# Nine dense tiles for ten in a four-layer graph kernel, with masks in halves and a second bank for the last rows

**Profiler page.** How to read it: one execution, slowest core, us unless ns; L and a number is a source line. 1 busy time by engine, 2 the same in 40 slices (tenths; PEclk the granted TensorE clock), 3 DMA queues, 4 the chain that set the end, 5 groups by cost and what they waited for, 6 DMA issues and landing times.

```text
span 1352.4 us, 15117 instructions
## 1 busy us (share of the span) xinstructions
PE 715.4 (53%) x4092; PEld 519.9 (38%) x4092; DVE 946.5 (70%) x2725; ACT 730.4 (54%) x1540; POOL 922.0 (68%) x973
## 2 busy tenths in 40 slices
PE   0000000000000034797798864899999759999983
PEld 0000000000000023465566663477676635677773
DVE  6798869887750532586777766788888736677764
ACT  7444333432030244566666673688888647777772
POOL 1677777777776774777666553777777657777776
PEclk9999999999999999998989996899999869999996
DMA  8988877873138531745454142333332334434321
GB/s 282 333 274 269 278 251 239 280 260 112 45 117 245 112 108 31 247 164 199 147 201 157 38 135 62 109 116 113 87 116 52 110 98 116 116 85 116 83 54 43
DMA packets 101103, 202.90 MB, mean 150 GB/s; under 512 B 17844, under 2 KB 47544, under 8 KB 95896
## 3 DMA queue, kind: packets, MB, share of 16 engines
q1 hardware_dynamic: 68920, 116.41, 25.1%
q0 software_dynamic: 32096, 85.49, 23.2%
HBM read 175.07 MB, written 26.76 MB: 149 GB/s over the span
## 4 chain that ended last, share of the span: by engine, by line
POOL 26%; PE 21%; DVE 18%; issue 15%; DMA 9%; ACT 7%; SPq 2%; POOLq 0%; DVEq 0%; ACTq 0%
POOL adj_groups L663 11%; POOL work L602 8%; PE ps_acc L899 6%; DMA work<-table,early_slots 5%; PE ps_big L872 4%; DVE rows L1389 3%; DVE work L1691 3%; PE ps_big L887 3%; POOL work L642 3%; POOL sorted_rows L612 2%; PE ps_big L865 2%; ACT work L1145 2%; POOL out_dram L631 2%; DVE work L1632 2%; DVE work L1683 2%
## 5 line engine op out<-in xcount | busy, mean ns | idle before, releaser
L663 POOL DMA_INDIRECT adj_groups<-table,rows x486 | 461.9, 950 | 185.7 <-issue 146.4
L602 POOL DMA_INDIRECT work<-table,early_slots x256 | 246.2, 962 | 119.0 <-issue 111.8
L899 PE MATMUL ps_acc<-hs_rows,pT 128*128 128x128 f32 x1920 | 262.4, 281 | 15.3 <-DVE u_s L1710 12.1
L899 PEld LDWEIGHTS ps_acc<-hs_rows,pT 128*128 128x128 f32 x1920 | 241.0, 197 | 18.8 <-issue 18.7
L1632 DVE CUSTOM_DVE_ANT_0 work<-ps_big,adj_groups 128x512 f32<-128x512 f32 x240 | 164.6, 687 | 94.9 <-ACT adj_groups L1138 72.7
L1043 ACT ACTIVATE hT<-adj_groups,minus_half 128x4096 bf16<-128x4096 int32 x32 | 118.7, 3708 | 170.5 <-DMA adj_groups<-in_adj_dram 170.5
L1153 ACT ACTIVATE pT<-ps_big 128x512 f32<-128x512 f32 x240 | 143.0, 596 | 125.0 <-PE ps_acc L899 119.1
L1350 DVE FIND_INDEX8 found_at<-ones,adj_groups 128x8 uint32<-128x520 int32 x256 | 176.4, 691 | 0.0
L887 PEld LDWEIGHTS ps_big<-ident,work 128*128 128x128 f32 x960 | 122.6, 144 | 97.2 <-ACT pT L1153 45.6
L720 PE MATMUL ps_big<-onehot_b,before_b 128*128 128x400 bf16 x2 | 0.8, 514 | 293.0 <-DVE onehot_b L1420 293.0
L887 PE MATMUL ps_big<-ident,work 128*128 128x128 f32 x960 | 148.3, 278 | 0.0
(11 more groups left out here) (223 smaller groups left out, 1369.5 us busy)
## 6 DMA issues: line engine op xcount, KB each, us to landing
adj_groups<-in_adj_dram SPq DMA_DIRECT2D x32, 2048.0 KB, 9.5
adj_groups<-mask SPq DMA_DIRECT2D x20, 1024.0 KB
mask<-adj_groups SPq DMA_DIRECT2D x10, 1024.0 KB, 4.2
adj_groups<-table,rows POOLq DMA_INDIRECT x486
hs_rows<-table SPq DMA_DIRECT2D x12, 512.0 KB, 6.4
work<-table,early_slots POOLq DMA_INDIRECT x256
rows<-sorted_rows SPq DMA_DIRECT2D x1, 2304.0 KB, 16.2
rows<-in_x_dram SPq DMA_DIRECT2D x4, 512.0 KB, 6.1
```

The costliest lines, as they stand in the source:

```text
L602: pool.indirect_dma_start(early_rows[:, b, k, :], None, tables[0], bass.IndirectOffsetOnAxis(ap=early_slots[:, b, k:k + 1], axis=0))\
L663: pool.indirect_dma_start(gathered[k % 3][:, s * width:(s + 1) * width], None, tables[layer], bass.IndirectOffsetOnAxis(ap=rows[:, t, s:s ...
L899: mm = pe.matmul(ps_acc[:, 0:D], pT[:, g % 2, b * P:(b + 1) * P], hs[:, j, :], start=(j == 0), stop=(j == T - 1))
```

**Starting point.**

| what | before |
|---|---|
| time, median of 3 runs | 1352.88 us (1351.35 to 1354.49) |
| the profiled execution, its time and its span | 1354.2 us, 1352.4 us |
| TensorE busy | 715.4 us (53%) |
| VectorE busy | 946.5 us (70%) |
| ScalarE busy | 730.4 us (54%) |
| GpSimd busy | 922.0 us (68%) |
| slot gathers of layers 1 to 3 (L663) | 486, 461.9 us busy |
| early gathers of layer 0 (L602) | 256, 246.2 us busy |
| largest shares of the chain that ended last | GpSimd 26%, TensorE 21%, VectorE 18%, issue 15% |

**Task.**

```python
h = relu(layernorm(x)); x = x + where(has_neighbour, max over neighbours of h, 0)       # layer 0
h = relu(layernorm(x)); s = (h@Wq) @ (h@Wk).T - (1 - (adj > 0)) * 1e6                   # layer 1
x = x + relu(relu(softmax(s) @ (h@Wv) @ W1 + b1) @ W2 + b2)
h = relu(layernorm(x)); e = leaky_relu((h * W[0]) @ h.T + b[0]); e = e where adj == 1   # layer 2
x = x + softmax(e) @ h                       # (heads 1 to 3 are for adj == 2, 3, 4)
h = relu(layernorm(x)); g = h @ W; e = leaky_relu(g@a1 [:, None] + g@a2 [None, :])      # layer 3
x = x + elu(softmax(e where adj > 0) @ g)
```

**Modification.**

- Tile 8 becomes sparse: 9 dense tiles for 10, so 72 chunks for 80 in each of three layers, one mask fewer, and 23 sparse tiles for 22.
- `RUNS` is tightened in tiles 3, 5, 7, 19 and 27, by one slot each. With tile 8's ten slots, a layer's gathers go from 162 to 170 (3 x 8 more); the late gathers of layer 0 go from 56 to 53.
- A mask is made by two instructions of 2048 columns, at steps 8n-5 and 8n-3, in place of one of 4096 at 8n-4; VectorE waits for each half where it uses it. The gather of a mask goes from step 8n-11 to 8n-10.
- Rows that finish after the last chunk put their last product of layer 1 into a free bank of `ps_big`, so that the next row's hidden product doesn't wait for `ps_f`.
- SyncE loads adjacency tile 0 ahead of the weights, tile 1 behind them and tile 2 when h is complete; the four stores of the first table go from SyncE's queue to ScalarE's, each right behind its part of h.

```diff
-RUNS = [(0, 23), (1, 15), (2, 13), (4, 12), (6, 11), (8, 10), (10, 9), (16, 8), (20, 7), (24, 6), (28, 5), (30, 4)]
+RUNS = [(0, 23), (1, 15), (2, 13), (3, 12), (5, 11), (7, 10), (10, 9), (16, 8), (19, 7), (24, 6), (27, 5), (30, 4)]
...
-HEAD = 9
+HEAD = 8
...
+    def late(self, f):
+        return self.finish[f] >= self.chunks
...
+        def delta_bank(f):
+            return ps_big[:, 0, 0:D] if plan.late(f) else ps_f[:, 0:D]
...
         @block.sync
         def _(sp):
+            def load_adj(t):
...
             for q in range(4):
                 sp.dma_start(xs[:, q * T // 4:(q + 1) * T // 4, :], ...).then_inc(x_in[q], 16)
+            load_adj(0)
             for dst, src in ((wq, Wq), (wk, Wk), (wv, Wv), (w1, W1), (w2, W2), (w3, W3)):
                 sp.dma_start(dst[:, :], src).then_inc(weights_in, 16)
...
-            for t in range(3):
-                load_adj(t)
-
             sp.wait_ge(pad_row_ready, 1)
             for layer in range(LAYERS):
                 sp.dma_start(tables[layer][0:1, :], table_pad[:, 0:widths[layer]]).then_inc(pads_in, 16)
-            for first in range(0, T, T // 4):
-                end = first + T // 4
-                sp.wait_ge(table0_ready, end)
-                sp.dma_start(table0[:, first:end, :], hs[:, first:end, :]).then_inc(tables_in, 16)
+            load_adj(1)
+            sp.wait_ge(table0_ready, T)
+            load_adj(2)
...
@@ gpsimd
-                        if layer == 1 and (g + 11) % 8 == 0 and 3 <= (g + 11) // 8 < ND:
-                            gather_mask((g + 11) // 8)
+                        if layer == 1 and (g + 10) % 8 == 0 and 3 <= (g + 10) // 8 < ND:
+                            gather_mask((g + 10) // 8)
...
@@ tensor, hidden_product and delta_product
-                            pe.wait_ge(delta_used, f)
+                            pe.wait_ge(*((hid_copied2, f) if plan.late(f - 1) else (delta_used, f)))
                         pe.matmul(ps_f[:, 0:P], w_v1[:, :], uT_s[:, f % 4, :], start=True, stop=True).then_inc(hid_ready2, 1)
...
                             pe.wait_ge(hid_copied2, f + 1)
-                            pe.matmul(ps_f[:, 0:D], hid_s[:, f % 4, :], w2[:, :], start=True, stop=True)\
+                            if plan.late(f):
+                                pe.wait_ge(s_used, CHUNKS)
+                                pe.wait_ge(delta_used, f)
+                            pe.matmul(delta_bank(f), hid_s[:, f % 4, :], w2[:, :], start=True, stop=True)\
                                 .then_inc(delta_ready2, 1)
...
@@ scalar
                     act.activation(hs[:, t, :], xs[:, t, :], ACT.Relu, ...).then_inc(table0_ready, 1)
+                act.wait_ge(table0_ready, (q + 1) * T // 4)
+                act.dma_start(table0[:, part, :], hs[:, part, :]).then_inc(tables_in, 16)
...
-                    act.activation(masks[n % 2], landing, ACT.Copy, bias=-big, scale=big).then_inc(mask_made, 1)
+                    for half in halves:
+                        part = slice(half * N // 2, (half + 1) * N // 2)
+                        act.activation(masks[n % 2][:, part], landing[:, part], ACT.Copy, bias=-big, scale=big)\
+                            .then_inc(mask_made, 1)
...
-                            if (g + 4) % 8 == 0 and 2 <= (g + 4) // 8 <= ND:
-                                make_mask((g + 4) // 8)
+                            for half, ahead in ((0, 5), (1, 3)):
+                                if (g + ahead) % 8 == 0 and 2 <= (g + ahead) // 8 <= ND:
+                                    make_mask((g + ahead) // 8, (half,))
...
@@ vector, chunk_scores and update
-                            if c == 0:
-                                dve.wait_ge(mask_made, n + 1)
+                            if c % 4 == 0:
+                                dve.wait_ge(mask_made, 2 * n + c // 4 + 1)
...
-                        dve.tensor_tensor(sum_d[:, :], ps_f[:, 0:D], b2_rows[:, :], ALU.add).then_inc(delta_used, 1)
+                        dve.tensor_tensor(sum_d[:, :], delta_bank(f), b2_rows[:, :], ALU.add).then_inc(delta_used, 1)
```

More of the change, by code:

```diff
@@ L452, in build @@
         heads = [0, 1, HEADS, 1]
+        table0 = tables[0][1:N + 1, :].rearrange("(t p) d -> p t d", p=P)
         @block.sync
         def _(sp):
+            def load_adj(t):
+                sp.dma_start(adj_groups[:, t % 3, :, 0:GROUP], adj[t * P:(t + 1) * P, :].rearrange("p (g w) -> p g w", w=GROUP))\
+                    .then_inc(scan_in[t % 3], 16)
             for q in range(4):
                 sp.dma_start(xs[:, q * T // 4:(q + 1) * T // 4, :], x_rows[:, q * T // 4:(q + 1) * T // 4, :]).then_inc(x_in[q], 16)
+            load_adj(0)
             for dst, src in ((wq, Wq), (wk, Wk), (wv, Wv), (w1, W1), (w2, W2), (w3, W3)):
@@ L466, in _ @@
             sp.dma_start(w0_rows[:, :], W2h[0, :].partition_broadcast(P)).then_inc(weights_in, 16)
-            def load_adj(t):
-                sp.dma_start(adj_groups[:, t % 3, :, 0:GROUP], adj[t * P:(t + 1) * P, :].rearrange("p (g w) -> p g w", w=GROUP))\
-                    .then_inc(scan_in[t % 3], 16)
-            for t in range(3):
-                load_adj(t)
             sp.wait_ge(pad_row_ready, 1)
@@ L477, in _ @@
                 sp.dma_start(tables[layer][0:1, :], table_pad[:, 0:widths[layer]]).then_inc(pads_in, 16)
-            table0 = tables[0][1:N + 1, :].rearrange("(t p) d -> p t d", p=P)
-            for first in range(0, T, T // 4):
-                end = first + T // 4
-                sp.wait_ge(table0_ready, end)
-                sp.dma_start(table0[:, first:end, :], hs[:, first:end, :]).then_inc(tables_in, 16)
+            load_adj(1)
+            sp.wait_ge(table0_ready, T)
+            load_adj(2)
             for t in range(3, T):
@@ L527, in sparse @@
                         for n in range(ND):
-                            sp.wait_ge(mask_made, n + 1 if n < ND - 1 else ND + 1)
+                            sp.wait_ge(mask_made, 2 * (n + 1 if n < ND - 1 else ND + 1))
                             b = n % 2 if n < ND - 1 else ND % 2
@@ L621, in gather_mask @@
                     else:
-                        pool.wait_ge(mask_made, n)
+                        pool.wait_ge(mask_made, 2 * n)
                     node = bass.IndirectOffsetOnAxis(ap=node0[:, plan.dense[n]:plan.dense[n] + 1], axis=0)
@@ L867, in dense_scores @@
                         if layer == 2 and g == 0:
+                            pe.wait_ge(delta_used, T)
                             pe.wait_ge(rowT_copied, LONGER + ND)
@@ L1099, in first_row, with make_mask @@
                                        ps_big[:, 1, 0:rest * P].rearrange("p (t d) -> p t d", d=D), ACT.Copy).then_inc(q_copied, 1)
-                def make_mask(n):
-                    if n < ND:
+                def make_mask(n, halves=(0, 1)):
+                    if n < ND and 0 in halves:
                         act.wait_ge(landing_in, 16 * (n + 1))
-                    if n >= 2:
+                    if n >= 2 and 0 in halves:
                         act.wait_ge(s_used, 8 * (n - 1))
```

**Predicted.** Limits were taken stage by stage, with GpSimd's gather issue bounding layers 2 and 3. Start -7, late layer 0 -2, layer 1 -15, layer 2 +4 and layer 3 +10 sum to -10: 1343 us, range 1329 to 1358.

**Outcome.** New time over old: 0.9896, so faster.

The kernel after takes 1338.59 us (median of 4 runs, 1336.42 to 1340.22) against 1352.22 us before in the same runs: a ratio of 0.9896, 95% interval 0.9876 to 0.9915, so 1.0% faster. The profiled execution's span goes from 1352.4 to 1336.3 us.

The account below looks back on a forecast made before the run.

Parts of the forecast that it names:

- The signs of all stages: Whole kernel: start and early gathers, late layer 0 and layer 1 get shorter; layers 2 and 3 get longer.
- fewer chunks: Layer 1: eight fewer chunks of 14 matmuls, at 2.8 us each, are -22 us.
- Layer 1, forecast -15: Layer 1: saved chunks, less added gathers, with the second bank and half masks helping, sum to -15 us.
- GpSimd's added gathers: Layer 1: GpSimd has 8 more gathers, with only 35 us of waits for used buffers to take them from.
- the shorter tail: Layer 1's last 23 us, TensorE busy for 11: the second bank shortens this; no size of its own.
- ease the lumps: Layer 1: half masks ease ScalarE's lumps; no size of its own.
- Layers 2 and 3, forecast +4 and +10: GpSimd's issue, 1.25 us a gather, is the limit; eight more are +10 us each, less layer 2's shorter tail.
- The tail of layer 2: Layer 2's end, GpSimd half idle while the last dense rows drain: saved chunks shorten it, -6 us.
- The start, forecast -7: Before the early gathers: table stores on ScalarE's queue land some 8 us sooner, and the stage keeps it: -7 us.
- The search: Early gathers: in the slower case (about 1368 us; chance of slower 0.20), the search, not the table, holds them.
- Late layer 0, forecast -2: Late layer 0: three late gathers fewer, -2 us.

**Why the prediction came out right in time and wrong in cause.**

The forecast was 1343 us, 1329 to 1358, and faster; the kernel took 1338.6 us for 1352.2, a gain of 13.6 us for a forecast of about 10. The signs of all stages were right. The reason given for the largest was not, and that the number came out so near is luck: the term that was priced there, fewer chunks, brought 5.5 of the 22.7 us measured, and a term without a price brought 12.8.

Layer 1 in eight kernels, one trace each. Us from its first gather to: the first copy of probabilities of the fifth dense row, the last such copy of all, the last gather, and the first gather of layer 2.

| kernel | fifth row | last copy | last gather | layer 2 |
|---|---|---|---|---|
| before: ten dense tiles, whole masks | 130.0 | 276.7 | 276.2 | 304.2 |
| before, with nine dense tiles and tighter slots | 131.3 | 249.6 | 277.1 | 298.7 |
| after, with whole masks | 131.0 | 245.7 | 273.2 | 294.3 |
| after, whole masks in a step without exponents | 133.8 | 238.8 | 266.6 | 287.7 |
| after, both halves in one step | 130.8 | 244.6 | 272.1 | 293.3 |
| after, with one bank | 132.3 | 232.9 | 260.4 | 281.9 |
| after | 132.1 | 232.8 | 260.4 | 281.5 |
| after, with ten dense tiles | 136.2 | 266.2 | 259.8 | 290.7 |

**The main cause.** The gain comes from layer 1 (304.2 to 281.5 us), and there mostly from the masks being made in two instructions that stand two steps apart. With whole masks put back, and everything else of the change kept, the kernel took 1349.9 us for 1338.6, and layer 1 294.3 us. ScalarE runs its work in order, and a mask of 4096 columns holds it for 3.6 us, after 1.3 us of exponents in the same step, where TensorE's step is about 2.8 us. At each of the last four masks TensorE stands idle for 3.1 to 3.3 us, and ScalarE's copies of probabilities for it are 5.8 to 6.3 us apart. At two of the four the trace names what TensorE waited for, a small ReLU that stands behind the mask in ScalarE's order; at the other two it names nothing. With the whole mask only moved into a step without exponents TensorE stands idle for 1.7 to 2.1 us there, each time until a small instruction of ScalarE behind the mask, and the kernel took 1345.1 us. With the halves in two steps the idle time is at most 1.4 us. With both halves back to back in the old step the kernel took 1352.4 us, and all the gain was lost. So both the exponents beside the mask and its length count. Of the 11.3 us of the whole kernel the move alone gives back 4.8; from the fifth dense row on it gives 9.7 of 14.0.

The halves gain only in those later rows. Up to the fifth row all the kernels with nine dense tiles stand within 3 us of each other, and a mask made a step sooner waits there for its adjacency rows to land: ScalarE's waits for them in layer 1 are 16.4 us in the kernel after and 13.8 with the whole mask a step sooner, but 3.2 with whole masks and 3.6 with both halves in the old step. What an earlier gather would bring was not tried.

The Trainium skill, Perfetto Trace Analysis, Optimizing Scalar/DVE Operations, says that where Scalar or Vector aren't saturated but cause bubbles on other engines, breaking instructions up may let the work finish sooner. The trace agrees: ScalarE is busy 54% of the span before, and splitting helped; but the halves back to back gave nothing, so here splitting paid only with the pieces spread.

**Layer 1, forecast -15, measured -22.7.** This step failed in its attribution. It took eight saved chunks at 2.8 us, 22 us, less GpSimd's added gathers, as the main term; gave the second bank the shorter tail; and left the masks a phrase ("ease the lumps") without a number. Measured: nine dense tiles and tighter slots alone shortened layer 1 by 5.5 us and made the whole kernel slower, 1357.5 us for 1352.6. The chunks did leave, and the dense work ended 27.1 us sooner (276.7 to 249.6 in the table), but 18 gathers and 4 scatters then followed it, where no gather had before, and the last gather was no sooner. The second bank, taken away alone with nine dense tiles, changed nothing (1337.7 us). The wait between VectorE and TensorE's last products, 23.4 us in layer 1 of the list of waits before, looked like the bank's gain; the shorter tail came with the fewer dense tiles instead (28.0 us before, 21.4 with nine and one bank, 30.9 with ten and two banks). The lump of ScalarE was there to be priced: a 3.6 us instruction against a step of 2.8 us, eight times.

**Layers 2 and 3, forecast +4 and +10, measured +5.4 and +8.1.** Right, and so was the mechanism. GpSimd prepares one gather every 1.25 us, waits for hardly anything else before them, and gets eight more: from the first gather to the last, layer 2 goes from 233.4 to 244.3 us and layer 3 from 234.6 to 244.4. The tail of layer 2 gives 5.6 us back (26.1 to 20.5), for a forecast of 6. The Trainium skill, Perfetto Trace Analysis, What "DMA-bound" means, counts an issuing engine's track full of DMA slices as a limit of its own, whose slices are descriptor generation and not data movement. The trace agrees: a slice of GpSimd is 0.95 us while the last gather's data takes 2.70 us to land, and the DMA engines are 34 to 37% busy in these layers.

**The price of the dense tile.** Added up, tile 8 made sparse costs more than it brings: with tile 8 dense again and all else kept, the kernel took 1330.3 us. Made sparse, it gains 9.2 us in layer 1, all of it behind the last gather, and loses 4.0 and 10.9 us in layers 2 and 3. The forecast had both sides of this sum before it, -22 us of chunks against gathers that were the limit in three layers, but never drew up the tile's own account.

**The start, forecast -7, measured -4.9 up to the sort.** The forecast had the table's stores land some 8 us sooner on ScalarE's queue. The last store was issued 9.1 us sooner (33.6 to 24.5), but took 10.4 us to land for 5.7, so the table was complete 4.4 us sooner, and the first gather followed it. What was mis-sized is the time to land; why it grew isn't shown. The search didn't eat the gain: from the first gather to the sort it takes 334.1 us for 334.6. The first gather comes at 33.3 to 37.0 us in the six traces with the new opening and at 39.5 and 40.4 in the two with the old, so a gain is shown, but not which of the new orders of loads and stores makes it. In the trace after, the chain passes from 24.5 to 35.5 us through the load of an adjacency tile and then through VectorE's search. That this load is what is left to gain there is read from one chain and was not tried.

**Late layer 0, forecast -2, measured -2.0.** Three gathers fewer.

Left open: layer 1 takes 298.7 us in the kernel before with nine dense tiles and tighter slots, and 294.3 us in the kernel after with whole masks. They differ in the second bank and the order of the first loads. The bank was tried alone only with halved masks, where it changed nothing. So the parts don't add up in full: 11.3 us for the halves and 4.9 for the start, less the 4.9 that nine dense tiles and tighter slots cost alone, are 11.3 of the 13.6 us.

**What to carry to other kernels.**

In a pipeline of several engines that each run in order, compare the longest single instruction of each with the length of a step: one of 3.6 us among steps of 2.8 stalls its neighbours even when the engine is idle half the time. Split it, and put the pieces into different steps, those with the least other work; split and left together they brought nothing. Where work is taken from one engine, ask what then ends last: here the dense work ended 27 us sooner and the last gather not at all. Where a change shifts work between two engines, draw up its account in each stage apart: the same tile was worth 9 us in one layer and cost 11 in another, and a bundle that is faster as a whole hid that its headline was the part to leave out.

**What the runs showed of the hardware.**

- The cost of ScalarE's activation is nearly proportional here, so splitting is cheap: 3.606 us for 4096 columns of int32 to bf16 and 1.909 us for 2048, 0.21 us for one more instruction (2 x 1.909 - 3.606). Back to back, two of 2048 took 3.70 us as one block, 0.09 us more than the whole.
- TensorE's granted clock was lower with less work. Over the gathers of layer 2 it was 0.97 of full speed before, a mean between the levels of 1.2 and 2.4 GHz, where TensorE was busy 92% of the time, and 0.91 after, where it was busy 84%; in that layer's tail, at 22% busy, it was 0.50, which is 1.2 GHz. The Trainium skill, Perfetto Trace Analysis, Matmul Optimizations, says that the matmul engine scales its power with its use; these rows agree as far as they go, since they show the clock and not the power. It isn't seen in the time of these layers, where GpSimd's gathers wait for hardly anything but their own issue.
- The first early gather came at 33.3 to 37.0 us in kernels whose opening is the same, and the sort at 368.3 to 371.3 us. A difference of 3 us at the start between single traces of two such kernels means nothing.
